# Stack copies of attention's q and k: eight of 16 partitions, or four of 32 strided partitions, with other slots around them

**Profiler page.** The page is one execution under the profiler, slowest core; times in us unless marked ns, Lnnn a source line. Parts: engine busy times, 40 slices in busy tenths (PEclk is TensorE's granted clock), DMA queues, the critical chain, the costliest instruction groups (busy, mean ns, idle before and its releaser), DMA issues. The chain is left out here.

```text
span 1663.4 us, 36023 instructions
## 1 busy us (share of the span) xinstructions
PE 1421.3 (85%) x9141; PEld 1176.2 (71%) x9142; DVE 844.3 (51%) x2484; ACT 757.2 (46%) x2268; POOL 472.7 (28%) x736
## 2 busy tenths in 40 slices
PE   7997789279999999974789889788828999996998
PEld 5774566279999999963556556555517999995887
DVE  3766587434343444322768788777733223221344
ACT  2221233144444444421878788778713444442322
POOL 1012277401111111113134435343231222212454
PEclk9998798689999999995989999999868999998999
DMA  3119011211111111107869787787432222221443
GB/s 102 52 61 335 7 70 63 98 58 45 50 44 50 44 50 45 50 30 158 125 122 176 149 177 147 156 150 151 86 101 86 69 71 71 69 73 63 129 135 116
DMA packets 108836, 159.42 MB, mean 96 GB/s; under 512 B 16458, under 2 KB 73012, under 8 KB 108532
## 3 DMA queue, kind: packets, MB, share of 16 engines
q1 hardware_dynamic: 84748, 100.20, 25.5%
q0 software_dynamic: 19104, 52.19, 11.3%
q10 hardware_dynamic: 4936, 6.48, 1.2%
HBM read 79.38 MB, written 45.88 MB: 75 GB/s over the span
## 5 line engine op out<-in xcount | busy, mean ns | idle before, releaser
L1124 PE MATMUL e_up_ps<-sb_e_xt,sb_v_spec 128*128 128x128 f32 x3408 | 406.6, 276 | 1.2 <-DVE sb_v_spec L1005 1.2
L1124 PEld LDWEIGHTS e_up_ps<-sb_e_xt,sb_v_spec 128*128 128x128 f32 x3408 | 394.7, 193 | 1.7 <-ACT sb_e_xt L1042 1.6
L1027 POOL DMA_DIRECT2D expert_rows<-sb_e_out x142 | 108.9, 767 | 603.3 <-DVE sb_e_out L1091 603.3
L1135 PE MATMUL e_out_ps<-sb_ffn,sb_e_h 128*128 x1136 | 268.9, 380 | 1.7 <-DVE sb_e_out L1091 1.7
L1135 PEld LDWEIGHTS e_out_ps<-sb_ffn,sb_e_h 128*128 128x128 f32 x1136 | 205.0, 190 | 24.4 <-issue 2.5
L1449 DVE TENSOR_REDUCE sb_d_neg_max<-d_s_ps 128x2 f32<-128x512 f32 x256 | 166.8, 682 | 79.0 <-PE d_s_ps L1524 76.5
L1338 ACT ACTIVATE sb_v_spec<-d_s_ps,sb_d_neg_max 128x256 f32<-128x256 f32 x384 | 181.4, 505 | 34.1 <-DVE sb_d_neg_max L1449 33.9
L1091 DVE TENSOR_TENSOR sb_e_out<-e_out_ps,sb_down_bias 128x256 f32<-128x256 f32 x142 | 60.3, 425 | 192.4 <-PE e_out_ps L1135 192.4
L1042 ACT COPY sb_e_xt<-e_xt_ps 128x256 f32<-128x256 f32 x142 | 52.9, 373 | 223.9 <-PE e_xt_ps L1110 223.9
L1080 DVE SCALAR_TENSOR_TENSOR sb_e_h<-e_up_ps,sb_e_up_cols,sb_e_act_out 128x128 f32<-128x128 f32 x284 | 80.0, 345 | 144.5 <-PE e_up_ps L1124 144.5
L1524 PE MATMUL d_s_ps<-sb_d_q_stack,sb_d_k_stack 64*128 64x256 f32 x512 | 99.4, 342 | 60.3 <-DMA sb_d_q_stack<-sb_ffn 55.9
(11 more groups left out here) (246 smaller groups left out, 2129.0 us busy)
## 6 DMA issues: line engine op xcount, KB each, us to landing
sb_e_xg<-routed_rows SPq DMA_DIRECT2D x142, 128.0 KB, 2.0
expert_rows<-sb_e_out POOLq DMA_DIRECT2D x142, 128.0 KB, 2.1
sb_d_k_stack<-sb_ffn SPq DMA_DIRECT2D x128, 128.0 KB, 5.5
sb_d_q_stack<-sb_ffn SPq DMA_DIRECT2D x128, 128.0 KB, 8.0
sb_ffn<-L_ffn_W SPq DMA_DIRECT2D x24, 512.0 KB, 10.1
sb_ffn<-L_ffn_ew SPq DMA_DIRECT2D x16, 512.0 KB, 9.2
sb_ctx_in<-ctx SPq DMA_DIRECT2D x16, 256.0 KB, 2.8
sb_x<-x SPq DMA_DIRECT2D x16, 256.0 KB, 2.9
```

Of the source, the lines that this page charges most:

```text
L1027: pool.dma_start(g.expert_out[layer][ds((s - 2) * P, P), :], out[p][:])\
L1124: k = nc.tensor.matmul(up_ps[u][q][:, f * P:(f + 1) * P], up_w[q][:, at:at + P], xt[q][:, c, :], start=c == 0, stop=c == KD - 1)
L1135: k = nc.tensor.matmul(out_ps[:, 0:D], h[p][:, f, :], w[:, ds(e, 1), at:at + D], start=f == 0, stop=f == KF - 1)
```

**Timings so far.**

| what | value |
|---|---|
| time, median of 3 runs | 1670.84 us (1666.67 to 1671.08) |
| the profiled execution: its own time, its span | 1665.02 us, 1663.4 us |
| busy over the span: TensorE, VectorE, ScalarE, GpSimd | 85%, 51%, 46%, 28% |
| granted TensorE clock, mean | 0.922 |
| copies into the k stack: count, size, median from issue to landing | 128, 128 KB, 5.5 us |
| copies into the q stack: count, size, median from issue to landing | 128, 128 KB, 8.0 us |

**Reference program.**

```python
def _L1_xattn_ref(q, k, v, Wq, Wk, Wv, Wo):
    Hh = 16; Dh = 16; scale = Dm ** (-0.5)
    qh = (q @ Wq.T).reshape(Bq, Nq, Hh, Dh).transpose(0, 2, 1, 3)
    kh = (k @ Wk.T).reshape(Bq, Lk, Hh, Dh).transpose(0, 2, 1, 3)
    vh = (v @ Wv.T).reshape(Bq, Lk, Hh, Dh).transpose(0, 2, 1, 3)
    attn = jnp.einsum('bhnc,bhlc->bhnl', qh * scale, kh)
    attn = jax.nn.softmax(attn, axis=2)
    attn = attn / jnp.sum(attn, axis=-1, keepdims=True)
    out = jnp.einsum('bhnl,bhlc->bhnc', attn, vh)
    return out.transpose(0, 2, 1, 3).reshape(Bq, Nq, Dm) @ Wo.T
x = x + jnp.tanh(g_xattn[1]) * _L1_xattn_ref(_layernorm(x), ctx_1024, ctx_1024, ...)
```

**Modification.** Each stack is filled by four copies instead of eight. Each copy takes a part of all 128 partitions of the source and writes every fourth partition of the stack, where before it took 64 partitions and wrote 16 neighbouring ones. The bytes are the same, and so is the pairing of rows of the k and q stacks; heads of a pair still have rows 0 to 63 and 64 to 127. The semaphore counts follow. Besides, slots move: k and q are made one slot earlier on TensorE, their halves one or two slots earlier on ScalarE and VectorE, and several weighted sums, scalings, output copies and routing parts move by one or two slots either way.

```diff
-TENSOR_AT = dict(ctx_t=12, k=14, v=24, xn_t=15, q=19, values=54, norm_t=58, y=60, route_t=67, logits=71,
+TENSOR_AT = dict(ctx_t=12, k=13, v=24, xn_t=15, q=18, values=54, norm_t=58, y=60, route_t=67, logits=71,
                  rank=78)
-SCALAR_AT = dict(ctx_t=13, k=16, v=26, xn=15, xn_t=18, q=20, norm_t=59, rows=66, route_t=69)
-VECTOR_AT = dict(k=18, q=23, values=57, y=65, pick=75, place=86, combine=11, moments=14)
-WEIGH_AT, OUT_AT, SCALE_AT = (36, 41, 46, 49), (43, 51), (38, 42, 45, 50)
+SCALAR_AT = dict(ctx_t=12, k=15, v=26, xn=15, xn_t=16, q=19, norm_t=59, rows=65, route_t=69)
+VECTOR_AT = dict(k=17, q=21, values=57, y=64, pick=76, place=87, combine=11, moments=14)
+WEIGH_AT, OUT_AT, SCALE_AT = (37, 41, 46, 48), (43, 52), (37, 43, 47, 49)
-POOL_AT = dict(row_rstd=65, gather=0, scatter=86, rstd=14)
+POOL_AT = dict(row_rstd=64, gather=0, scatter=87, rstd=14)
...
-                for u in range(2):
-                    for i in range(COPIES):
-                        r0, part = u * (COPIES * C) + i * C, part_of[name][i]
-                        src = parts[name][u * (P // 2):(u + 1) * (P // 2), part * KD:(part + 1) * KD, :]
-                        sp.dma_start(stacked[name][par][r0:r0 + C, :, :].bitcast(f32), src)\
-                            .then_inc(stack_in[name][par], 16)
+                for i in range(COPIES):
+                    part = part_of[name][i]
+                    dst = stacked[name][par][i:P:COPIES, :, :].bitcast(f32)
+                    sp.dma_start(dst, parts[name][:, part * KD:(part + 1) * KD, :]).then_inc(stack_in[name][par], 16)
...
-                        pe.wait_ge(stack_in[name][par], filled(n, par, 16 * 2 * COPIES))
+                        pe.wait_ge(stack_in[name][par], filled(n, par, 16 * COPIES))
```

More of the change, by code:

```diff
@@ L1309, in high_parts @@
                 if not isinstance(n, int) or n > 0:
-                    act.wait_ge(stack_in[name][1 - par], filled(n - 1, 1 - par, 16 * 2 * COPIES))
+                    act.wait_ge(stack_in[name][1 - par], filled(n - 1, 1 - par, 16 * COPIES))
                 dst = parts[name][:, 0:KD, :].rearrange("p a b -> p (a b)").bitcast(fr)
```

**Effect.** Change in run time: -3.0%.

The change took the kernel from 1670.96 us (median, 1666.67 to 1678.07) to 1622.16 us (1619.6 to 1624.5): a ratio of 0.9704 with a 95% interval of 0.9667 to 0.974, or 48.8 us less. The profiled execution took 1624.5 us, with a span of 1622.9 us. The prediction was 1636 us in a range of 1612 to 1662. Some executions of a kernel fall into a slower state, in which the trace shows a lower granted clock; every time and ratio here is of the others.

What follows compares the result with a forecast made beforehand. With the q-stack wait of 2.8 us per batch covered, TensorE and ScalarE were to bound the kernel; 2.2 us off each of 16 batches, 35 us, gave 1670.8 - 35 = 1636 us, range 1612 to 1662.

Steps and rivals of the forecast that it cites:

- the wait for the q stack sets the batch: Attention: each batch's loop ends in TensorE waiting for copies into the q stack, 33.0 us in 12 waits, 2.8 us per batch.
- fewer issues start the last copy 3 us earlier: Sync queue in attention: four 256 KB copies issue in 2 to 3 us instead of 5.72, so the last starts 3 us earlier.
- nothing need be counted for rows on all partitions: Stack copies in attention: touching all partitions instead of 16 may land the same bytes sooner, but counted as nothing.
- the earlier slots give about 3 us of slack: Attention: VectorE's half of q moves two slots earlier, about 1.7 us a slot, giving q about 3 us of slack.
- The size: Attention: 2.2 us saved in each of 16 batches, 35 us in all, from 1670.8 to 1636 us.
- the two causes that the prediction counted: Attention: fewer copy issues, 3 us, and earlier slots, about 3 us; together they exceed the 2.8 us wait per batch.
- The limit: Attention: once the wait is gone, TensorE, 84.47 us busy in 100, and ScalarE, 80.54, bound the kernel.
- the discount: Attention: not all of the 2.8 us wait per batch comes back, as TensorE and ScalarE then bound; 2.2 us expected.
- The way it could have become slower: Attention: DMA bandwidth, busy at 0.78, holds the landing; ScalarE waits about 1 us more per batch: 16 us, 1687 us; chance 0.09.

**Why the time fell by more than predicted, and mainly for another reason.**

**Main cause.** The copies into the q and k stacks write rows spread over the partitions, and such copies keep the DMA engines busy for less time for the same bytes: the hardware queue, which carries them, took 25.5% of the engines' time before and 18.8% after. With that, TensorE's wait for the q stack, which ended nearly every batch's loop, went. Shown by experiment: with the new slots and eight issues kept, strided rows instead of neighbouring ones moved the time from 1659.4 to 1621.6 us, and the new copies with all the old slots took 1615.2 us (the kernel before on the same chip: 1677.0 us). Why neighbouring rows are slower stays open.

**That the wait for the q stack sets the batch: right.** Between 860 and 1160 us TensorE had stood 33.0 us for it, and its weight load 5.4 us; after, neither has any such wait there, and the waits that stood behind it shrank too, ScalarE's for the k product from 24.1 to 5.7 us. This was the step that gave the direction.

**That fewer issues start the last copy 3 us earlier: right as an event, wrong as the main cause.** The q stack's issues did go from 5.72 to 2.54 us. But eight strided copies, issued in 5.06 us, gave the change's time (1621.6 against 1622.2 us), and four copies of 32 neighbouring rows, issued in 2.54 us with the new slots (the same work, though the scores are others than the reference's), took 1651.0 us, only 8 us less than eight of 16 neighbouring rows with those slots. The stack waited mainly not for the issues but for the engines' work on the copies.

**That nothing need be counted for rows on all partitions: the failed step.** The prediction named the spread (with too many rows: one copy of the change writes 32 partitions, not all) and gave it zero. With the new slots, spreading the rows of eight copies was worth 37.8 us (1659.4 to 1621.6). The trace had a sign of it: the DMA line stood at 9 through the q copies while only 184 GB/s moved. In such a stretch a copy ends later because the engines are slow at it, so starting it earlier helps little and a better shape helps much; after the change the same kind of stretch moved 284 GB/s on the mean and reached 369 to 437 GB/s.

**That the earlier slots give about 3 us of slack: worth something only while the copies were slow.** With the old copies the new slots brought 0.9% (ratio 0.9914, 0.9881 to 0.9947). With the new copies no gain from them is seen: 1615.2 us with the old slots, 1621.6 us on the same chip for eight strided copies with the new ones. Two remedies for one wait do not add.

**The size: in the range in part by luck.** The prediction took 2.2 us off each of 16 batches, 35 us, as TensorE's and ScalarE's own work would take some of the 2.8 us back. Measured between batches it was 26.3 - 23.5 = 2.8 us, 42 us over 15 steps; the two traced executions differ by 40.5 us, and the medians by 48.8 us. But the two causes that the prediction counted gave less than it said: the run with both, four issues and the new slots, but neighbouring rows, took 25.3 us a batch, only 1.0 us off (by the medians 1677.0 to 1651.0 us on one chip, 26 us). The spread, counted at zero, made up the difference. TensorE could take the gain up: it is busy for 96.7 us in 100, up from 84.5, and the mean granted clock of that stretch was 0.98 instead of 0.95. The limit was named rightly and reached; it lay lower than the discount assumed.

**The way it could have become slower** (DMA bandwidth holds the landing, ScalarE waits for earlier slots) did not come: the engines' share in attention fell from 0.78 to 0.53. But the pipeline is sensitive to slots that don't fit: with TensorE's k and q one slot later, and the other engines' new slots kept, the kernel took 1714.1 us.

**What to carry to other kernels.**

Where the DMA engines are full but the rate is poor, look at which partitions one copy writes before counting issues: 16 or 32 strided rows ran far better here than as many neighbouring ones, with the same bytes. When a kernel ends in a wait for a transfer, find out whether it waits for the issue, the engines or the latency, and try the transfer's shape first; moving its start was the weaker remedy here and added nothing once the transfer was fast. Slots of engines that hand work to each other belong together: moving TensorE's k and q alone cost 92 us.

**What the runs showed of the hardware.**

Spreading the destination of copies within the on-chip memory cut the engines' time per byte: with the same slots, bytes and packets the hardware queue took 20.7% of the engines' time instead of 26.2%. And 32 neighbouring rows were no better than 16 (27.3% and 26.2% with the same slots).

An issue of a stack copy took about 0.63 us with 256 KB (2.54 us for four) and with 128 KB (5.06 us for eight).

Score matmuls of neighbouring heads use different halves of the 128 rows, and where nothing stands between them on TensorE, the trace often shows two heads in the time of one. With the new copies and the old slots, 34 of the 52 groups of four such matmuls between 800 and 1100 us took 0.50 or 0.51 us, and the others 0.73 to 0.97 (start, duration, instructions):

```profile
1008.22 0.50 PE L1522 MATMUL d_s_ps<-sb_d_q_stack,sb_d_k_stack 64*128 64x256 f32 x2
...
1009.24 0.51 PE L1522 MATMUL d_s_ps<-sb_d_q_stack,sb_d_k_stack 64*128 64x256 f32 x4
```

The Trainium skill, "TensorEngine Tiling (Array Packing)", section "Key Properties", has it that different tiles can run matmuls in parallel; the second row agrees, as far as the trace's modelled ends go. The old slots leave five slots of a step without another operation on TensorE, the new ones three, since k and q moved into empty slots. The score matmuls were busy for 104.5 us with the old slots and 114.1 us with the whole change, and with the old copies for 99.4 and 114.4 us. That may be the 7 us by which the new copies with the old slots were quicker; it is argued from the program's order and these rows, and not shown. The one run that put TensorE's k and q back, with five such slots again, stalled elsewhere and had them busy for 121.0 us.
